# A CIN and top-MLP recommender tower: weights loaded ahead of everything, and the scratch written one group ahead of the plane loads

### What is the reference?

```python
def _cin_layer(h0, h, W):                       # F0 = 39, D = 32
    Wr = W.reshape(F0, Fi, K)
    return jnp.einsum('bid,bjd,ijk->bkd', h0, h, Wr)

e = jnp.stack([tbl_f[ids[:, f]] for f in range(39)], axis=1)   # (1024, 39, 32)
conv1 = _cin_layer(e, e, W1)                    # W1 (39*39, 128)
hidden1, final1 = conv1[:, :64, :], conv1[:, 64:, :]
conv2 = _cin_layer(e, hidden1, W2)              # W2 (39*64, 128)
z = jnp.sum(jnp.concatenate([final1, conv2], axis=1), axis=2)  # (1024, 192)
h = jnp.concatenate([z, dense_ctx], axis=1)     # (1024, 208)
h = jnp.maximum(h @ W_top1 + b_top1, 0.0)       # 512
h = jnp.maximum(h @ W_top2 + b_top2, 0.0)       # 256
y = h @ W_top3                                  # (1024, 1)
```

### What was edited?

ScalarE issues all weight loads at the beginning, behind those of the first layer, with each source row as one run of memory; w2 goes in one transfer of 128 rows instead of two, and the two halves of w1f and w1g are padded from 109 to 112 rows. SyncE, before it loads the planes of group k (k from 1 on), waits for and writes the gather batches of group k+1 too. The writes of group k itself were then issued a group earlier.

```diff
@@ -69,6 +69,10 @@
 
     def last_granule(b):
         return ((b + 1) * P - 1) // (UNITS * PADF)
+
+    def batches_ahead(k):
+
+        return 0 if k < 0 else last_batch(min(k + (k > 0), NK - 1)) + 1
 
     WRITES = [0] * NK
     for b in range(NB):
@@ -192,7 +196,7 @@
                         sp.dma_start(xs_d[k, F + again0:F + again1, cols], units[p:p + again1 - again0, :]).then_inc(s_x[k % NX], 16)
 
             for k in range(NK):
-                for b in range(last_batch(k - 1) + 1 if k else 0, last_batch(k) + 1):
+                for b in range(batches_ahead(k - 1), batches_ahead(k)):
                     write_units(b)
 
                 sp.wait_ge(s_x[k % NX], written(k))
@@ -242,25 +246,16 @@
             act.dma_start(ident_f[:, :], ident).then_inc(s_ident, 16)
             act.dma_start(w1s[:, :, :], w1a).then_inc(s_w1, 16)
             act.dma_start(w1t[:, :, :], w1b).then_inc(s_w1, 16)
-            def load_last_layers(k):
-                if k == 1:
-                    act.dma_start(w1f[:, :, :], w1fa).then_inc(s_w1f, 16)
-                if k == 2:
-                    act.dma_start(w1g[:, :, :], w1fb).then_inc(s_w1f, 16)
-                if k == 3:
-                    act.dma_start(w2f[:, 0:ILO // 2, :], w2[:, 0:ILO // 2, :]).then_inc(s_w2, 16)
-                if k == 4:
-                    act.dma_start(w2f[:, ILO // 2:ILO, :], w2[:, ILO // 2:ILO, :]).then_inc(s_w2, 16)
-                if k == 5:
-                    act.dma_start(f1_sb[FIN1:FIN1 + NCTX, :], ctxT).then_inc(s_mlp, 16)
-                    act.dma_start(wt1c_sb[:, :], wt1c).then_inc(s_mlp, 16)
-                if k == 6:
-                    act.dma_start(wt1f_sb[:, :], wt1f).then_inc(s_mlp, 16)
-                    act.dma_start(wt2_sb[:, :, :], wt2).then_inc(s_mlp, 16)
-                if k == 7:
-                    act.dma_start(wt3_sb[:, :], wt3).then_inc(s_mlp, 16)
-                    act.dma_start(bt1_sb[:, :], bt1).then_inc(s_mlp, 16)
-                    act.dma_start(bt2_sb[:, :], bt2).then_inc(s_mlp, 16)
+            act.dma_start(w2f[:, :, :].rearrange("p i m -> p (i m)"), w2.rearrange("p i m -> p (i m)")).then_inc(s_w2, 16)
+            act.dma_start(w1f[:, :, :].rearrange("p i m -> p (i m)"), w1fa.rearrange("p i m -> p (i m)")).then_inc(s_w1f, 16)
+            act.dma_start(w1g[:, :, :].rearrange("p i m -> p (i m)"), w1fb.rearrange("p i m -> p (i m)")).then_inc(s_w1f, 16)
+            act.dma_start(wt2_sb[:, :, :].rearrange("p i m -> p (i m)"), wt2.rearrange("p i m -> p (i m)")).then_inc(s_mlp, 16)
+            act.dma_start(wt1c_sb[:, :], wt1c).then_inc(s_mlp, 16)
+            act.dma_start(wt1f_sb[:, :], wt1f).then_inc(s_mlp, 16)
+            act.dma_start(f1_sb[FIN1:FIN1 + NCTX, :], ctxT).then_inc(s_mlp, 16)
+            act.dma_start(wt3_sb[:, :], wt3).then_inc(s_mlp, 16)
+            act.dma_start(bt1_sb[:, :], bt1).then_inc(s_mlp, 16)
+            act.dma_start(bt2_sb[:, :], bt2).then_inc(s_mlp, 16)
 
             def copy(dst, src):
                 return nc.scalar.activation(dst, src, ACT.Copy)
@@ -359,7 +354,6 @@
                     copy_pg(k - 1)
                 if k < NK:
                     place_x(k)
-                    load_last_layers(k)
             behind(NK + 1)
 
         @block.tensor
@@ -408,7 +402,7 @@
                 at, n = in_chunk(c)
                 if fields[0] == 0:
                     if c == 0:
-                        pe.wait_ge(s_w2, 32)
+                        pe.wait_ge(s_w2, 16)
                     else:
                         pe.wait_ge(s_fc, NM * c)
                     pe.wait_ge(s_pgc, NF * CHUNKS[c][1])
@@ -551,8 +545,8 @@
 
     third = fields // 3
     w1v = w1.reshape(fields, fields, k1)[:, :, hidden:]
-    w1fa = np.zeros((96 + third, third, fin1), w1.dtype)
-    w1fb = np.zeros((96 + third, third, fin1), w1.dtype)
+    w1fa = np.zeros((112, third, fin1), w1.dtype)
+    w1fb = np.zeros((112, third, fin1), w1.dtype)
     for p0, n, i0 in [(0, fields, 2 * third), (64, 2 * third, third), (96, third, 0)]:
         w1fa[p0:p0 + n] = w1v[0:n, i0:i0 + third]
         w1fb[p0:p0 + i0] = w1v[i0:i0 + third, 0:i0].transpose(1, 0, 2)
```

### What does the profiler show before the change?

One profiled execution on the slowest core, in us unless ns is written; L12 is line 12 of the kernel. 1 busy time (PEld: TensorE's weight loads), 2 busy tenths in 40 slices (PEclk: granted clock), 3 DMA queues, 4 the chain that ended last, 5 costly groups with the idle time before them and its releaser, 6 DMA issues.

```text
span 561.4 us, 7313 instructions
## 1 busy us (share of the span) xinstructions
PE 412.9 (74%) x2304; PEld 230.7 (41%) x2304; DVE 291.7 (52%) x457; ACT 290.5 (52%) x915; POOL 309.7 (55%) x324
## 2 busy tenths in 40 slices
PE   0007683525777688888888888888888898888868
PEld 0002331111323344445553444455535565465447
DVE  5306470606657368557576666756565665444400
ACT  0002564231666646665657666666574556656652
POOL 5777777777777575776777667777673000000000
PEclk9999698676999899999999999999999999999988
DMA  1074866586597787787878888887887765650000
GB/s 53 14 203 127 229 160 159 134 223 167 131 230 199 199 232 198 197 206 197 208 206 223 229 207 215 219 205 193 213 199 208 204 186 159 173 163 10 0 1 0
DMA packets 44208, 93.75 MB, mean 167 GB/s; under 512 B 14053, under 2 KB 19663, under 8 KB 44170
## 3 DMA queue, kind: packets, MB, share of 16 engines
q1 hardware_dynamic: 32170, 84.49, 55.6%
q0 software_dynamic: 10240, 5.26, 6.1%
q10 hardware_dynamic: 1760, 3.54, 2.2%
HBM read 85.64 MB, written 7.61 MB: 166 GB/s over the span
## 4 chain that ended last, share of the span: by engine, by line
PE 44%; DMA 19%; ACT 9%; SPq 9%; POOL 8%; DVE 6%; issue 5%
PE bank_H L368 21%; PE bank_C L368 14%; DMA op<-xs_d 10%; POOL gath L173 8%; SPq L203 7%; DMA xs_d<-gath 7%; PE bank_G L368 6%; DVE z L234 6%; ACT gq L266 3%; ACT pq L266 3%; ACT hx L266 2%; PE bank_T L375 2%; PE bank_X L383 1%; DMA gath<-in_table,ids_sb 1%; DMA base_sb<-in_base 1%
## 5 line engine op out<-in xcount | busy, mean ns | idle before, releaser
L234 DVE TENSOR_TENSOR z<-op 117x512 f32<-117x512 f32 x448 | 278.8, 695 | 227.0 <-DMA op<-xs_d 165.0
L173 POOL DMA_INDIRECT gath<-in_table,ids_sb x320 | 309.4, 967 | 117.2 <-issue 95.4
L368 PE MATMUL bank_H<-z,w1s 117*64 117x512 f32 x896 | 211.0, 618 | 2.3 <-DVE z L234 2.1
L368 PE MATMUL bank_G<-xblk,hx 128*103 128x156 f32 x512 | 85.2, 310 | 51.4 <-ACT gq L266 29.3
L368 PEld LDWEIGHTS bank_H<-z,w1s 117*64 117x64 f32 x896 | 61.6, 141 | 128.2 <-issue 81.6
L368 PEld LDWEIGHTS bank_G<-xblk,hx 128*103 128x103 f32 x512 | 68.7, 171 | 67.4 <-ACT gq L266 37.6
L266 ACT ACTIVATE pq<-bank_G 64x240 f32<-64x240 f32 (+1 forms) x192 | 64.6, 337 | 39.7 <-PE bank_G L368 37.0
L266 ACT ACTIVATE gq<-bank_G 39x156 f32<-39x156 f32 (+5 forms) x288 | 80.5, 279 | 3.4
L383 PE MATMUL bank_X<-ident_f,xh 103*128 103x103 f32 x128 | 18.4, 270 | 80.5 <-DMA xh<-xs_d 80.5
L266 ACT ACTIVATE xblk<-bank_X 32x156 f32<-32x156 f32 x256 | 74.3, 290 | 2.2
L266 ACT ACTIVATE h_sb<-bank_H 128x512 f32<-128x512 f32 x32 | 19.1, 598 | 72.5 <-PE bank_H L368 72.5
(11 more groups left out here) (21 smaller groups left out, 72.0 us busy)
## 6 DMA issues: line engine op xcount, KB each, us to landing
op<-xs_d SPq DMA_DIRECT2D x448, 156.0 KB
gath<-in_table,ids_sb POOLq DMA_INDIRECT x320
xh<-xs_d SPq DMA_DIRECT2D x64, 78.0 KB
xs_d<-gath SPq DMA_DIRECT2D x48, 80.0 KB
xs_d<-gath SPq DMA_DIRECT2D x56, 36.0 KB
w2f<-in_w ACTq DMA_DIRECT2D x2, 640.0 KB, 20.1
xs_d<-gath SPq DMA_DIRECT2D x8, 64.0 KB
wt_sb<-in_wt ACTq DMA_DIRECT2D x1, 512.0 KB
```

Source lines behind the costliest of these rows:

```text
L173: pool.indirect_dma_start(out=gath[:, b % NG, j, :], out_offset=None, in_=table, in_offset=bass.IndirectOffsetOnAxis(ap=ids_sb[:, j, b:b + ...
L234: nc.vector.tensor_tensor(z[:, n, cols], op[:, k % NO, a, cols], op[:, k % NO, b, cols], ALU.mult).then_inc(s_z, 1)
L368: return nc.tensor.matmul(dst, lhsT, rhs, start=first, stop=last)
```

### What were the times without the change?

| | us |
|---|---|
| median of 3 runs | 564.29 (563.16 to 565.81) |
| the profiled execution, its own time | 563.25 |
| its span in the trace | 561.4 |

### What was expected?

Transfers bound the chain until about 255 us, then TensorE with ScalarE's copies. Some 24 us from early weights, plus hidden write landings, gave 564.3 - 25 = 539 us, between 528 and 554; faster 0.89, same 0.05, slower 0.06.

### What happened to the run time?

The kernel now needs 4.2% less time.

The changed kernel takes 539.83 us (539.40 to 540.64, four runs) against 563.72 us before on the same chip: the ratio is 0.9584, with a 95% interval of 0.9533 to 0.9635. The profiled execution has a span of 538.0 us against 561.4.

What follows compares the result with a forecast made beforehand.

Steps and rivals of the forecast that it cites:

- Two steps behind the number: Weights loaded in the idle first 30 us, some 24 us gained; each scratch write's landing hidden behind the group before.
- The steps named for group 13: Tenth batch ends near 214 us, plane loads issued about 219, 6 to issue, 8 to land, 7 of products, matmuls near 240.
- the weights' term: Plane loads at 84 and 122 us, slowed beside later layers' weights: loading those in the first 30 us saves some 24 us.
- The sum: Whole run: 564.3 - 25 = 539 us, most of the 25 from the weights.
- both sides: Write ahead: each write's landing hidden behind the group before, but group k also waits for the batch of group k+1.
- The other side: Batch wait up to 20 us in the gather-bound part, landings not shortened, TensorE's stretch 10 us later: 574 us; slower 0.06.
- Its first half: Gather-bound part: waiting for the next group's batch costs up to 20 us (16 gathers).
- Its second half: DMA engines stay full, so that the landings don't shorten.

Runs made afterwards that it cites:

- a second kernel with the same sequence of transfers: The changed kernel with the batches of group k+1 written after the plane loads of group k instead of ahead of them: 532.53 us, ratio 0.9456.

### Why the predicted time was right, and its account of the gain only in part

**The time.** 539 us was forecast and 539.83 measured. That they agree to 1 us is luck. Two steps behind the number were off and cancelled: moving the weights was worth 32 us and not 24, and writing the scratch a group ahead, put down as a gain of about 1 us, took 7 back. 32 less 7 is the 25 that was forecast.

**Where the kernel is bound: right in kind.** The prediction said that TensorE bounds the run from group 13 on, that the groups before wait for transfers, and that the gain would be an earlier start of the bound stretch. The main matmuls of group 13 were forecast near 240 us and start at 242.13, against 263.94; those of group 31 start 21.8 us earlier, and between the two lie 266.3 us in both kernels, so the change moved nothing there, as was said. The steps named for group 13 came about: its plane loads were forecast to be issued at about 219 us and were issued from 218.30, and VectorE's products of it start at 233.88. But they did not set the 242.13. TensorE with ScalarE's copies had bound the run since group 9, at 187.28 us, which the prediction did not see, and each group behind it was worked at TensorE's own pace. Before group 9 the chain is now mostly GpSimd's gathers (20% of the span, where DMA transfers are 3%), and no longer transfers. Another 1.6 us came behind the last group, with a granted clock of 0.83 instead of 0.69 in a stretch of 10 us; that was not forecast either.

**The size and the reason of the weights' term: wrong.** The prediction put 24 us on the weights: the excess of two plane loads on the chain, of 17.62 and 22.82 us, over an undisturbed one of 8.14, "while the later layers' weights were on the same DMA engines". Alone, the move of all the weights to the beginning (with its padding, and SyncE's order left as before) takes the kernel from 564.73 to 532.74 us, 32 us. The sum counted landings only. SyncE's queue also took 12.81 us to issue the fourteen plane loads of group 4, where it took 5.67 for those of group 3, and those 7 us are on the chain too; with 112 rows in w1f and w1g it took 5.68. Added to the 24 they give 31, close to the 32 measured; that match was not tested apart. The reason fails for a part: it reads as a shared load, but from 91 to 103 us, with all plane loads of group 3 issued for over 5 us and TensorE and VectorE nearly idle, the DMA engines were busy for only 0.32 of the time, at 85 GB/s. The prediction gave the padding, a part of the change, no role at all. Padding two weight arrays from 109 to 112 rows, with nothing moved, gives 546.23 us from 563.80: 17.6 us for six rows of zeros. In that run the same 12 us show a share of 0.81 and 214 GB/s.

**The main cause of the measured gain** is that the weights' transfers no longer stand among the early plane loads: moved alone they give 32.0 us, and the write ahead alone gives nothing. Over half of what they cost there, 17.6 us, came from the form of two of them, w1f and w1g, 354 KB each, and padding those two where they stood gives that part back. Transfers of 109 rows went at the pace of one DMA engine: with 109 rows at the beginning of the kernel, where hardly anything else runs, ScalarE's queue used 6.2% of sixteen engines (one is 6.25%) from 15 to 24 us and moved 0.22 MB, some 24 GB/s. By these numbers the two arrays need about 30 us (an estimate: 0.73 MB at 24 GB/s). Beside plane loads it was slower: in the kernel before, ScalarE's queue needed until about 101 us for 0.36 MB, the size of w1f, which it had issued at 66.9. With 112 rows each landed in about 10 us. VectorE waits for all fourteen loads of a group, so a piece of one of them that waits on the busy engine holds up everything, while the other engines idle. The Trainium skill, page "DMA: Bandwidth & Descriptors", section "Why a DMA increments its semaphore by 16 and not by 1", states that a transfer issued by ScalarE or SyncE runs on the largest number of engines up to 16 that divides the slowest dimension of both sides. By that rule 109, a prime, gives 1 and 112 gives 16, and the trace agrees with both: 6.2% of sixteen engines for 109 rows, and landings of about 10 us for 112, where one engine at 24 GB/s would need 15 (an estimate: 0.37 MB at 24 GB/s). That other transfers wait in line on that very engine is argued, as the profile used here does not tell the engines apart. It rests on the low share of 0.32, and on the first half of w2, 128 rows issued behind w1g, which took 33.1 us to land, where with the padding neither half took more than 10.0.

**The rest of the weights' 32 us,** some 14 us, goes with the place: padded weights in their old places took 546.23 us, padded weights at the beginning 532.74. About 3.05 MB of later weights at the 214 GB/s of the busy windows are 14 us of DMA time (an estimate), in a stretch where the engines are busy for about 0.8 of the time. That fits, but it was not tested apart. The 17.6 and the 14 are not two independent parts of the measured gain: the whole change with 109 rows takes 539.46 us, the same as with 112 (539.83), so in the changed kernel the padding is worth nothing. Narrow transfers at the beginning delay VectorE's products of group 0 by 10 us (54.55 against 44.45) and those of group 3 by nothing (103.78 against 104.77), since the gathers give the pace there. Either remedy cures the narrow transfers; the move cures the rest too.

**Writing the scratch a group ahead: the wrong sign.** The prediction named both sides, the hidden landing as a gain and the wait for the next group's batch as a cost, did not price them against each other, and left a gain of about 1 us in the sum. Alone, this part gives 564.09 us against 564.73, a ratio of 0.9982 (0.9939 to 1.0024): nothing. With the weights moved it costs some 7 us (539.83 with it, 532.74 without, and 532.53 in a second kernel with the same sequence of transfers; the intervals of the ratios, 0.9533 to 0.9635 with it and 0.9402 to 0.9528 without, lie apart). The traces with the weights moved show how. From 60 to 260 us SyncE waited 23.3 us for writes to land without the write ahead and not at all with it; but its waits for gathers rose from 22.0 to 64.4 us, and those for VectorE to free the planes' buffers fell only from 24.3 to 12.0. The sum is 69.6 us without and 76.4 with it. Group 3 needs batch 2, and its loads now wait for batch 3: its products start at 104.77 us, against 90.42 where only the weights were moved. In the gather-bound part a batch comes every 20 us (sixteen gathers of 0.97 us and 0.3 of issue), and the wait for a write to land was 3.9 us on average there (23.3 over six) and 5.4 at most, so the longer wait was bought for the shorter one. The delay then stays: the products of group 13 start at 233.88 us against 226.76, and TensorE, which bounds the run from there on, does not make it up.

**The other side** of the forecast, 574 us by an added wait for batches and landings that do not shorten, did not come about. Its first half was real and cost 7 us. Its second half was not: with only the weights moved, SyncE's wait for writes to land fell from 42.7 to 23.3 us.

### What carries over to other kernels?

Look at the number of rows of every transfer that runs beside the critical ones: here two arrays of 109 rows beside the plane loads cost 17.6 us, and padding them to 112 with zeros was enough to win that back. Moving such transfers to where nothing waits for the engines cures them as well, and the 14 us of ordinary traffic with them. The sign in a profile is a wait for a DMA while the DMA share is low (0.32 at 85 GB/s here): then the question is which engine is late, not how much is moved. And before a producer is run a step ahead in an in-order queue, compare the wait that is hidden (3.9 us on average for a landing) with the wait for input that is moved in front of the consumer (up to 20 us for a batch); what is early must not stand ahead of what is ready.

### What did the runs show of the hardware that was not expected?

- Transfers of 109 rows of 3.3 KB ran at some 24 GB/s and used 6.2% of sixteen DMA engines, which is one, with nothing but gathers beside them; beside plane loads some 34 us went by for the bytes of one of them. Those of 112 rows of the same size landed in 9.1 and 12.7 us at the beginning of the kernel, and in 9.9 and 10.2 us among plane loads.
- Issuing can block as well. With 109 rows at the beginning, ScalarE's queue took 8.4 us to issue the second such transfer, directly behind the first, where the one of 112 rows took 0.44 us. In the kernel before, SyncE's queue took 12.81 us to issue fourteen plane loads beside the narrow transfers, where it took 5.68 with 112 rows.
